# A two-layer graph kernel: its prologue rebuilt, the mean of the values moved to TensorE, and dense products between the scores and the first product

## The chip, the cores and the metric

One Trainium2 chip, one of its cores. The metric is the device time of one execution in microseconds; the median of the runs is compared. A core has TensorE (matrix products into PSUM), VectorE, ScalarE, GpSimd (called POOL in the profile) and SyncE (SP), each with a queue of its own that is worked off in order. They wait for each other through semaphores. Transfers are issued from the queues of SP, ScalarE and POOL.

## The reference

```python
def reference(x, adj, a, w1, w2, w3, bias):          # x 8192x128, adj 8192x8192 of 0 and 1
    h = maximum(layernorm(x), 0)
    e = leaky_relu(h @ a[:128] + (h @ a[128:]).T, 0.01)
    att = softmax(where(adj > 0, e, -9e15), axis=1)  # a row without neighbours: the mean of all h
    x = x + att @ h
    h = maximum(layernorm(x), 0)
    x = x + (adj == 1) @ (h @ w1) + (adj == 2) @ (h @ w2) + (adj == 3) @ (h @ w3) + bias
    return x
```

The layer normalisation subtracts the mean of a row and divides by the root of its variance plus 1e-5. The adjacency matrix holds only 0 and 1 with the inputs at hand, so only the product with `w1` counts; a general path stands ready for other matrices.

## The kernel before

The rows of x are 64 tiles of 128 rows (`NT`), grouped into 8 chunks of 8 tiles (`NLC`, `LC`) and 16 groups of 4 tiles (`NCH`, `CH`). The fast path, `fast_layers`, has these parts.

**Prologue.** SP loads x chunk by chunk into `h` (the tile `values`). For each chunk VectorE takes statistics of 8 tiles (L1242, L1245) and adds the epsilon (L1247), ScalarE takes the root (L965), VectorE makes the reciprocal and the shift (L1254, L1256), and ScalarE then normalises with a relu tile by tile (L971). The scores h·a1 and h·a2 of a group of tiles are made in one of two ways. For the groups in `BY_PE` TensorE transposes four tiles (L1481), ScalarE copies them to `hT` (L980), and TensorE multiplies them by the two columns of `aw` (L1489). For the six groups in `BY_DVE` VectorE multiplies by rows of a, spread over all partitions (`dot`, L1226), and sums (L1230). POOL keeps a running sum of the tiles in `total` (L1049, L1052), from which the mean for rows without neighbours is made; between two additions it issues loads of the adjacency matrix (L1031).

Then comes a short chain, from the scores to the first product. VectorE takes the largest score and the largest negated one for each partition (L1272 to L1275), TensorE transposes them (L1493), VectorE takes their maximum (L1277) and splits it (L1279), TensorE spreads it (L1496), VectorE bounds the exponents (L1283 to L1287), ScalarE takes three exponentials (L982 to L984), and VectorE makes `pair` and from it `ranks` (L1292 to L1301). TensorE transposes the ranks (L1501, L1504), and ScalarE and VectorE copy one half each into `rise` (L987, L1308). ScalarE weighs the values of each tile by the exponential, into `ef` as f16 and into `h` (L930, L932), and VectorE makes the remainders (`value_tails`, L1235).

**Stages 0 to 7.** The 8192 rows of the result are 8 blocks of 1024 (`NB`, `WB`), one to a stage. A stage has 32 units (`UB`). A unit is two tiles of neighbours against the 1024 rows: VectorE makes 2 mask tiles of 128x1024 (`masks`, L1105) from the loaded bytes in `a8`, and TensorE takes 2 x 8 x 3 = 48 products of 129 columns (`weigh`, L1392 to L1396), the 129th column being the denominator. There are three mask buffers (`MASKS`), so VectorE may be up to three units ahead. At place 2 of the next stage VectorE finishes the block (`finish`, L1133 to L1152) and at place 4 it measures it (`measure`, L1158 to L1163). Later stages also do part of the second layer inside the units (`add_near`, L1414).

**Order of the loads.** POOL issues the adjacency matrix in 256 loads (`load`, 256 KB each as bytes), with at most 12 in flight (`FLIGHT`) and 36 kept (`KEPT`). SP stores most of them in a scratch for the last phase (L850), after the store of the row of ranks. The order of ScalarE's queue is written out by hand; in it `rise_for(1)` waits for that store before the values of the fourth part are weighed.

**Last phase.** The rest of the second layer is multiplied from the scratch (`part_of`, L1442).

## Time and profile before

| what | value |
|---|---|
| median of 3 runs | 1272.05 us (1270.35 to 1272.07) |
| the profiled execution's own time | 1272.37 us |
| its span, from the first to the last instruction | 1269.2 us |
| TensorE busy | 1215.7 us, 96% of the span |
| VectorE busy | 934.6 us, 74% |
| POOL and ScalarE busy | 165.5 and 131.0 us |

The span is 3.2 us shorter than the time of the same execution. Shares of busy time are means over all stages. Times in the rows below are us from the span's start unless marked ns.

### The profile page before, as it was taken

What the parts mean: (1) busy time and instruction counts of PE and PEld (TensorE: products, weight loads), DVE (VectorE), ACT (ScalarE), POOL (GpSimd) and SP (SyncE); (2) the same over time, 40 slices, a digit from 0 to 9 for tenths busy, and PEclk for the clock granted to TensorE, in tenths of its full rate; (3) what the DMA queues carried; (4) which work ended last, traced back from release to release, by engine and by line L of the source; (5) the groups of instructions that cost most, each with busy time, mean ns of one, the idle gap of its engine ahead of it and who ended that gap; (6) DMA issues with size and microseconds to landing.
All of it is one profiled execution on the core that took longest, in us unless ns stands there. A gap on an engine that the chain in (4) does not pass through costs nothing.

```text
span 1269.2 us, 33378 instructions
## 1 busy us (share of the span) xinstructions
PE 1215.7 (96%) x14728; PEld 967.5 (76%) x14728; DVE 934.6 (74%) x1279; ACT 131.0 (10%) x336; POOL 165.5 (13%) x284
## 2 busy tenths in 40 slices
PE   3589989999999999999999999999999999999997
PEld 3589989989988898888888888888888554444443
DVE  7799998898889779777977796778766544463322
ACT  5574011001001000100010001000100100000000
POOL 5431111111111111111111111100000000000000
PEclk9999999999999999999999999999999999999999
DMA  9999999999999999999999998741100572963402
GB/s 197 108 148 166 167 182 175 167 190 175 169 186 173 154 142 169 150 133 135 162 135 111 98 120 88 68 42 52 35 35 2 183 282 82 364 233 133 169 31 68
DMA packets 105750, 177.05 MB, mean 139 GB/s; under 512 B 8592, under 2 KB 41424, under 8 KB 105600
## 3 DMA queue, kind: packets, MB, share of 16 engines
q0 software_dynamic: 38992, 75.19, 55.7%
q1 hardware_dynamic: 39504, 79.74, 18.2%
q10 hardware_dynamic: 27104, 19.93, 5.1%
q8 instruction: 118, 1.93, 0.6%
q14 instruction: 32, 0.26, 0.1%
HBM read 326.31 MB, written 49.84 MB: 296 GB/s over the span
## 4 chain that ended last, share of the span: by engine, by line
PE 75%; DVE 2%; issue 0%; ACT 0%; DVEq 0%
PE fp_bank L1442 18%; PE fp_bank L1414 14%; PE fp_bank L1394 14%; PE fp_bank L1392 13%; PE fp_bank L1396 13%; DVE fp_seen L1125 1%; PE fp_bank L1432 1%; PE fp_bank L1468 1%; PE fp_bank L1424 0%; DVE fp_both L1105 0%; DVE fp_xin L1147 0%; DVE fp_xin L1152 0%; DVE fp_ef L1363 0%; ACT fp_values L923 0%; DVE fp_ef L1368 0%
## 5 line engine op out<-in xcount | busy, mean ns | idle before, releaser
L1105 DVE SCALAR_TENSOR_TENSOR fp_both<-fp_rise,fp_ranks,fp_a 128x1024 f32<-128x1024 f32 x512 | 631.4, 1282 | 155.6 <-issue 154.4
L1392 PE MATMUL fp_bank<-fp_ef,fp_both 128*128 128x129 f16 x4096 | 716.3, 220 | 9.4 <-DVE fp_both L1105 5.7
L1394 PE MATMUL fp_bank<-fp_ef,fp_both 128*128 128x129 f16 x4096 | 716.7, 223 | 0.0
L1396 PE MATMUL fp_bank<-fp_ef,fp_both 128*128 128x129 f16 x4096 | 716.1, 219 | 0.0
L1392 PEld LDWEIGHTS fp_bank<-fp_ef,fp_both 128*128 128x128 f16 x4096 | 397.7, 97 | 24.5 <-issue 11.4
L1394 PEld LDWEIGHTS fp_bank<-fp_ef,fp_both 128*128 128x128 f16 x4096 | 400.1, 98 | 13.1
L1396 PEld LDWEIGHTS fp_bank<-fp_ef,fp_both 128*128 128x128 f16 x4096 | 408.8, 100 | 0.0
L1031 POOL DMA_DIRECT2D fp_a<-in_adjG x256 | 135.7, 531 | 659.2 <-DMA fp_a<-in_adjG 216.1
L1414 PE MATMUL fp_bank<-fp_a,fp_values 128*128 128x512 fp8e4 x896 | 211.6, 379 | 0.0
L1442 PE MATMUL fp_bank<-fp_a,fp_values 128*128 128x512 fp8e4 x832 | 184.4, 381 | 0.0
L1442 PEld LDWEIGHTS fp_bank<-fp_a,fp_values 128*128 128x128 f16 x832 | 81.5, 98 | 95.0 <-issue 1.1
L1414 PEld LDWEIGHTS fp_bank<-fp_a,fp_values 128*128 128x128 f16 x896 | 83.1, 98 | 79.3
L1125 DVE SCALAR_TENSOR_TENSOR fp_seen<-fp_a,fp_seen 128x1024 int32<-128x1024 int32 x52 | 63.7, 1225 | 50.5 <-DMA fp_a<-a_scratch 48.7
L1114 DVE SCALAR_TENSOR_TENSOR fp_seen<-fp_a,fp_seen 128x512 int32<-128x512 int32 x112 | 76.8, 686 | 0.0
L1442 PE MATMUL fp_bank<-fp_both,fp_values 128*128 128x512 fp8e4 x320 | 72.8, 381 | 0.0
L1442 PEld LDWEIGHTS fp_bank<-fp_both,fp_values 128*128 128x128 f16 x320 | 31.6, 99 | 38.4 <-issue 1.1
L894 ACT ACTIVATE fp_part<-fp_bank,fp_bcol,fp_unscale 128x512 f32<-128x512 f32 x14 | 10.1, 773 | 386.4 <-PE fp_bank L1414 386.4
L1125 DVE SCALAR_TENSOR_TENSOR fp_seen<-fp_both,fp_seen 128x1024 int32<-128x1024 int32 x20 | 24.5, 1225 | 21.2 <-DMA fp_both<-a_scratch 20.3
L907 ACT ACTIVATE fp_tmp<-fp_xin,fp_shift,fp_rstd 128x128 f32<-128x128 f32 x64 | 25.5, 482 | 122.9 <-DVE fp_shift L1169 122.9
L1075 POOL DMA_DIRECT2D fp_ef<-x_scratch x2 | 3.4, 1712 | 242.5 <-DMA x_scratch<-fp_xin 166.7
L1363 DVE SCALAR_TENSOR_TENSOR fp_ef<-fp_bank,fp_unscale,fp_a 128x512 f32<-128x512 f32 x14 | 10.4, 750 | 32.3 <-PE fp_bank L1442 32.3
L1481 PE MATMUL fp_bank<-top_ident,fp_values 128*128 128x128 f32 x40 | 10.9, 429 | 16.7 <-ACT fp_values L971 16.7
(112 smaller groups left out, 405.6 us busy)
## 6 DMA issues: line engine op xcount, KB each, us to landing
fp_a<-in_adjG POOLq DMA_DIRECT2D x256, 256.0 KB, 36.0
a_scratch<-fp_a SPq DMA_DIRECT2D x144, 256.0 KB, 30.0
fp_a<-a_scratch SPq DMA_DIRECT2D x52, 512.0 KB, 6.0
fp_both<-a_scratch SPq DMA_DIRECT2D x20, 512.0 KB, 6.7
fp_values<-in_x SPq DMA_DIRECT2D x8, 512.0 KB, 7.9
fp_xin<-in_x ACTq DMA_DIRECT2D x8, 512.0 KB, 26.6
x_scratch<-fp_xin ACTq DMA_DIRECT2D x8, 512.0 KB, 26.7
fp_ef<-x_scratch POOLq DMA_DIRECT2D x2, 2048.0 KB, 18.5
```

Of the source, the lines that this page charges most:

```text
L907: nc.scalar.activation(tmp[:, t, :], xin[:, t, :], ACT.Relu, bias=shift[:, t:t + 1], scale=rstd[:, t:t + 1]).then_inc(normed, 1)
L1031: pool.dma_start(a8[:, n % KEPT, :].bitcast(U8), adjG[i * NG + p // 2, :, p % 2 * 2:p % 2 * 2 + 2, :].rearrange("p t w -> p (t w)")).then_ ...
L1105: nc.vector.scalar_tensor_tensor(out=both[:, n % MASKS, jj, :, :].rearrange("p w k -> p (w k)").bitcast(F32), in0=rise[:, i % 2, :], scala ...
L1114: nc.vector.scalar_tensor_tensor(out=seen[:, 0:UNIT // 4], in0=a8[:, n % KEPT, :].bitcast(I32), scalar=OTHER_BITS, in1=seen[:, 0:UNIT // 4 ...
L1125: nc.vector.scalar_tensor_tensor(out=seen[:, :], in0=again[f % SLOTS][:, i % H, :, :].rearrange("p j w -> p (j w)") .bitcast(I32), scalar= ...
L1392: nc.tensor.matmul(acc(i, t), hi, ef[:, j, 0, :], start=fresh, stop=False, skip_group_check=True)
L1394: nc.tensor.matmul(acc(i, t), hi, ef[:, j, 1, :], start=False, stop=False, skip_group_check=True)
L1396: last = nc.tensor.matmul(acc(i, t), lo, ef[:, j, 0, :], start=False, stop=False, skip_group_check=True)
L1414: last = nc.tensor.matmul(near(half), vw[:, j, k, :], a8[:, n % KEPT, at:at + 512], start=(first and jj == 0 and k == 0), stop=False, skip ...
L1432: last = nc.tensor.matmul(side(i, k)[:, q * P:(q + 1) * P], hT[:, k, q * P:(q + 1) * P], wt[:, :], start=True, stop=True)
L1442: last = nc.tensor.matmul(chunk(c), vw[:, g * GT + jj, k2, :], again[f % SLOTS][:, k, jj, half * 512:(half + 1) * 512], start=(fresh and j ...
L1468: last = nc.tensor.transpose(chunk(c)[:, t * P:(t + 1) * P], oT[:, c, t * P:(t + 1) * P], ident[:, :])
```

## The change

The two orders and their constants are new: `BY_DVE` has five groups instead of six, so TensorE scores eleven. ScalarE no longer waits for the root: it only subtracts the mean and takes the relu (`eased`), since the factor 1/std can be applied later. The root of all 64 variances is taken once, after the statistics. The scores are multiplied by 1/std together; `h` gets the column std instead of ones, and the factors of the values carry 1/std. The last 8 tiles are centred by VectorE.

POOL's running sum is gone. Instead TensorE adds, in each unit of stage 0, four products with two columns: the weighted values against `backs`, the reciprocal of the weights in two f16 parts. In stage 1 the sum is spread and becomes `mean_h`, and the first `finish` moves from place 2 to 4, its `measure` from 4 to 5.

The chain is shorter: one maximum instead of two, no split, no scaling of the ranks. The negative maximum is taken with the maxima of the weights, later. Both halves of `rise` are copied by ScalarE, and the first mask tile of unit 0 is made in two halves. ScalarE fetches the first rows of x (`fetch(0)`) after these copies instead of at the start.

Thirteen dense products of 512 columns that nobody reads (`busy`) stand between the scores and the first product, in four places: 4, 1, 6 and 2. The diff, cut to its core:

```diff
-BY_DVE = (2, 5, 7, 10, 13, 15)
+BY_DVE = (3, 6, 9, 14, 15)
+NEASED = 14
+DVE_ORDER = [("stats", 0), ("stats", 1), ("stats", 2), ("stats", 3), ("dot", 3), ("stats", 4), ("stats", 5), ("dot", 6),
+             ("stats", 6), ("dot", 9), ("stats", 7)]
+BUSY = (4, 1, 6, 2)
...
 # ScalarE
-                fetch(0)
-                for c in range(NLC + 2):
-                    if c < NLC:
-                        act.wait_ge(biased0, c + 1)
-                        nc.scalar.activation(std0[:, span(c)], var0[:, span(c)], ACT.Sqrt).then_inc(rooted0, 1)
...
+                act.dma_start(rise[:, 1, 0:2 * D], a_rows.partition_broadcast(P)).then_inc(across_in, 16)
+                act.wait_ge(warmed, 1)
+                nc.scalar.activation(warm[:, :], warm[:, :], ACT.Sqrt).then_inc(warmed, 1)
+                for k in range(NEASED):
+                    act.wait_ge(centred0, k // KC + 1)
+                    for t in range(k * CH, (k + 1) * CH):
+                        nc.scalar.activation(h[:, t, 0:D], h[:, t, 0:D], ACT.Relu, bias=away[:, t:t + 1]
+                                             ).then_inc(eased, 1)
+                    if k >= 2 and k - 2 in BY_PE:
+                        transfer(k - 2)
+                transfer(NEASED - 2)
+                act.wait_ge(biased0, 1)
+                nc.scalar.activation(std0[:, :], var0[:, :], ACT.Sqrt).then_inc(rooted0, 1)
+                transfer(NEASED - 1)
...
+                for k in range(2):
+                    act.wait_ge(risen, k + 1)
+                    nc.scalar.activation(rise[:, 0, k * 512:(k + 1) * 512], bank[:, 4 + k, :], ACT.Copy
+                                         ).then_inc(rise_out, 1)
+                fetch(0)
...
 # POOL
+                nc.gpsimd.memset(seen[:, :], 0).then_inc(unseen, 1)
-                for c in range(NLC):
-                    pool.wait_ge(normed0, (c + 1) * LC)
...
-                        nc.gpsimd.tensor_tensor(total[:, :, :], total[:, :, :], now, ALU.add).then_inc(totalled, 1)
-                    for n in range(4 * c, 4 * c + 4):
-                        load(n)
+                for n in range(KEPT):
                     load(n)
...
 # VectorE
+                for what, k in DVE_ORDER:
+                    if what == "stats":
+                        stats_of(k)
+                    else:
+                        dot(k)
+                nc.vector.tensor_scalar(var0[:, :], mv0[:, :, 1], EPS, None, ALU.add).then_inc(biased0, 1)
+                for t in range(NEASED * CH, NT):
+                    nc.vector.tensor_scalar(h[:, t, 0:D], h[:, t, 0:D], mv0[:, t, 0:1], 0.0, ALU.subtract,
+                                            ALU.max).then_inc(eased_late, 1)
+                dot(NEASED)
+                dve.wait_ge(rooted0, 1)
+                nc.vector.reciprocal(rstd0[:, :], std0[:, :]).then_inc(inverted0, 1)
+                nc.vector.tensor_copy(h[:, :, D], std0[:, :]).then_inc(columned, 1)
+                dot(NCH - 1)
...
+                value_tails(0)
+                weight_ends()
+                nc.vector.reciprocal(back[:, :], src[:, :]).then_inc(backed, 1)
...
+                        if n == 0 and jj == 0:
+                            for k in range(2):
+                                at = slice(k * 512, (k + 1) * 512)
+                                dve.wait_ge(rise_out, k + 1)
+                                nc.vector.scalar_tensor_tensor(
...
-                        if pos == MASKS - 1:
+                        if pos == (4 if i == 1 else MASKS - 1):
                             finish(i - 1)
-                        if pos == 4:
+                        if pos == (5 if i == 1 else 4):
                             measure(i - 1)
...
 # TensorE
+                        if i == 0:
+                            if n == 0 and jj == 0:
+                                pe.wait_ge(backed, 3)
+                            for k in range(2):
+                                last = nc.tensor.matmul(bank[:, 7, 0:2], ef[:, j, k, 0:D], backs[:, j, :],
+                                                        start=(pos == 0 and jj == 0 and k == 0), stop=False,
+                                                        skip_group_check=True)
...
+                def busy(times, at):
+                    for _ in range(times):
+                        nc.tensor.matmul(bank[:, at, :], dense[:, 0:P], dense[:, :], start=True, stop=True)
...
+                busy(BUSY[0], 0)
+                pe.wait_ge(ended0, 2)
+                nc.tensor.transpose(bank[0:1, 6, 0:P], most[:, :], ident[:, :]).then_inc(crossed, 1)
+                busy(BUSY[1], 0)
                 pe.wait_ge(ended0, 3)
+                pe.wait_ge(wide_one, 1)
+                nc.tensor.matmul(bank[:, 7, 0:1], ones[:, :], rowmax[:, :], start=True, stop=True).then_inc(spread, 1)
+                busy(BUSY[2], 0)
+                pe.wait_ge(paired, 4)
...
+                busy(BUSY[3], 0)
```

## Rows read from the trace of the kernel before

**Rows 1.** The page: TensorE's granted clock in 40 slices, tenths of full speed
```profile
PEclk9999999999999999999999999999999999999999
```

**Rows 2.** Sums by stretch: busy by engine (instructions), clock, DMA share, GB/s
```profile
12.60:66.70 54.10, 30.63 (x132) 26.85 (x132) 44.82 (x157) 37.66 (x103) 34.75 (x43) 1.00 1.08 131
66.70:72.20 5.50, 5.45 (x51) 5.48 (x52) 5.50 (x6) 4.24 (x15) 1.05 (x2) 1.00 1.07 107
72.20:158.60 86.40, 86.38 (x1494) 86.22 (x1492) 83.91 (x77) 28.29 (x96) 18.97 (x30) 1.00 1.06 166
```

**Rows 3.** Timeline of VectorE in stage 0: start, length, what
```profile
85.06 1.25 DVE L1235 TENSOR_TENSOR fp_ef<-fp_values,fp_ef 128x1032 f16<-128x1032 f32 x1 [1.78 <-ACT fp_values L932]
...
95.81 1.22 DVE L1235 TENSOR_TENSOR fp_ef<-fp_values,fp_ef 128x1032 f16<-128x1032 f32 x1
...
106.52 1.22 DVE L1235 TENSOR_TENSOR fp_ef<-fp_values,fp_ef 128x1032 f16<-128x1032 f32 x1
```

**Rows 4.** Timeline of ScalarE after the wait for the row of ranks
```profile
80.22 0.41 ACT L930 ACTIVATE fp_ef<-fp_values,fp_srcs 128x129 f16<-128x129 f32 x1 [9.29 <-DMA rise_scratch<-fp_row]
```

**Rows 5.** Timeline of the prologue: statistics, a dot, TensorE's group, ScalarE's turn
```profile
6.28 1.64 DVE L1242 BATCH_NORM_STATS2 fp_stats<-fp_values 128x6 f32<-128x128 f32 x8 [6.28 <-DMA fp_values<-in_x]
7.84 0.62 DVE L1245 BATCH_NORM_AGGREGATE fp_mv<-fp_stats 128x2 f32<-128x6 f32 x8
...
12.27 0.28 POOL L1038 TENSOR_SCALAR_AFFINE_SELECT top_ident<-top_ident 128x128 f32<-128x128 f32 x1 [10.06 <-issue]
...
21.30 0.90 PEld L1481 LDWEIGHTS fp_bank<-top_ident,fp_values 128*128 128x128 f32 x4
...
22.41 1.22 DVE L1226 TENSOR_TENSOR fp_tmp<-fp_values,fp_rise 128x1024 f32<-128x1024 f32 x1
...
23.76 0.90 PEld L1481 LDWEIGHTS fp_bank<-top_ident,fp_values 128*128 128x128 f32 x4
...
24.80 1.64 DVE L1242 BATCH_NORM_STATS2 fp_stats<-fp_values 128x6 f32<-128x128 f32 x8
...
45.51 0.57 ACT L980 ACTIVATE fp_hT<-fp_bank 128x512 f32<-128x512 f32 x1
...
45.99 3.18 ACT L971 ACTIVATE fp_values<-fp_values,fp_shift,fp_rstd 128x128 f32<-128x128 f32 x8
```

**Rows 6.** Timeline: an operation of VectorE beside POOL's addition
```profile
27.32 2.81 DVE L1256 SCALAR_TENSOR_TENSOR fp_shift<-fp_mv,fp_rstd 128x8 f32<-128x8 f32 x1
...
27.87 2.22 POOL L1052 TENSOR_TENSOR fp_part<-fp_part,fp_values 128x1024 f32<-128x1024 f32 x1
```

**Rows 7.** Timeline of the chain from the maximum to the first masks
```profile
56.63 0.37 PE L1493 MATMUL fp_bank<-top_ident,fp_ends 128*2 128x128 f32 x1 [3.36 <-DVE fp_ends L1275]
...
60.98 1.97 PE L1501 MATMUL fp_bank<-top_ident,fp_ranks 128*128 128x128 f32 x8 [2.77 <-DVE fp_ranks L1301]
...
63.87 2.78 DVE L1105 SCALAR_TENSOR_TENSOR fp_both<-fp_rise,fp_ranks,fp_a 128x1024 f32<-128x1024 f32 x2 [0.19 <-DVE fp_rise L1308]
```

**Rows 8.** First weight loads (timeline), and the two-column score products (groups by line)
```profile
66.72 0.11 PEld L1392 LDWEIGHTS fp_bank<-fp_ef,fp_both 128*128 128x128 f16 x1 [4.01 <-issue]
66.76 0.10 PEld L1394 LDWEIGHTS fp_bank<-fp_ef,fp_both 128*128 128x128 f16 x1
...
L1489 PE MATMUL fp_bank<-fp_aw,fp_hT 128*128 128x2 f32 x80 | 18.0, 349 | 9.1 <-ACT fp_hT L980 9.0
```

**Rows 9.** Timeline around the first finish, VectorE and TensorE
```profile
166.10 4.86 DVE L1105 SCALAR_TENSOR_TENSOR fp_both<-fp_rise,fp_ranks,fp_a 128x1024 f32<-128x1024 f32 x4
...
168.72 0.22 PE L1392 MATMUL fp_bank<-fp_ef,fp_both 128*128 128x129 f16 x1 [1.78 <-DVE fp_both L1105]
...
170.88 1.64 DVE L1158 BATCH_NORM_STATS2 fp_stats<-fp_xin 128x6 f32<-128x128 f32 x8
...
173.24 14.45 DVE L1105 SCALAR_TENSOR_TENSOR fp_both<-fp_rise,fp_ranks,fp_a 128x1024 f32<-128x1024 f32 x12
```

**Rows 10.** Groups by line, 0 to 66.7 us: the adjacency loads
```profile
L1031 POOL DMA_DIRECT2D fp_a<-in_adjG x30 | 16.2, 550 | 16.1 <-DMA fp_a<-in_adjG 16.1
```

More of the change, by code:

```diff
@@ L806, in fast_layers @@
         product = tmp[:, :, :].rearrange("p (k t) d -> p k t d", k=2)
-        total = part[:, :, :].rearrange("p k w -> p (k w)").rearrange("p (t d) -> p t d", d=D)
         flat = rise_row.rearrange("t p -> (t p)")
@@ L1104, in masks @@
                         j = 2 * p + jj
+                        if n == 0 and jj == 0:
[3 more added lines that the diff above has]
+                                nc.vector.scalar_tensor_tensor(
+                                    out=both[:, 0, 0, at, :].rearrange("p w k -> p (w k)").bitcast(F32),
+                                    in0=rise[:, 0, at], scalar=ranks[:, 1, j:j + 1], in1=a8[:, 0, at].bitcast(U8),
+                                    op0=ALU.max, op1=ALU.mult).then_inc(masks_ready if k else half_ready, 1)
+                            continue
                         nc.vector.scalar_tensor_tensor(
@@ new lines, in stats_of @@
+                def stats_of(c):
+                    dve.wait_ge(loaded[c], 16)
+                    for t in range(c * LC, (c + 1) * LC):
+                        nc.vector.bn_stats(out=stats0[:, t, :], in_=h[:, t, 0:D]).then_inc(counted0, 1)
+                    for t in range(c * LC, (c + 1) * LC):
+                        dve.wait_ge(counted0, t + 1)
+                        nc.vector.bn_aggr(out=mv0[:, t, :], in_=stats0[:, t, :]).then_inc(averaged0, 1)
+                    dve.wait_ge(averaged0, (c + 1) * LC)
+                    nc.vector.tensor_scalar(away[:, span(c)], mv0[:, span(c), 0], -1.0, None,
+                                            ALU.mult).then_inc(centred0, 1)
@@ L1510, in _ @@
                         pe.wait_ge(tailed, 3 + n // 4)
-                    if i == 0 and pos == 18:
-                        pe.wait_ge(totalled, NLC + 2)
-                        pe.wait_ge(topped0, 1)
-                        for t in range(2):
-                            last = nc.tensor.matmul(bank[:, 7, 0:D], nth[:, :], total[:, t, :], start=(t == 0),
-                                                    stop=(t == 1))
-                        last.then_inc(meant, 1)
                     if i == 1 and pos == 0:
```

202 lines of the change are left out of this document (88 added, 114 removed).

## The prediction

> **What bounds the kernel now.** I read the page first. TensorE is busy 96% of the span (the table above), and its clock row stays at 9 all the way [rows 1]. A share over 1269 us mixes stages, so I then read the stretch sums [rows 2]. From 12.6 to 66.7 us TensorE is busy 30.6 of 54.1 us: this is the prologue, and nothing of the large product runs in it. From 66.7 to 72.2 us it runs 51 products, 0.108 us each. From 72.2 to 158.6 us it runs 1494 in 86.4 us, 0.0578 us each, without a gap. The reader is to see two things. The end of the prologue moves everything behind it, because after it TensorE has no slack to give back. And the first products take twice the later time per product: 129 columns in 0.108 us is the 1.2 GHz level, in 0.0578 us the 2.4 GHz level, though the throttle row says 1.00 in both stretches. That row does not show this change of level; spacing does.
>
> VectorE is a second limit, close behind. It builds four units of masks plus one part of value tails in 106.52 - 95.81 = 10.71 us, 2.68 us a unit [rows 3]. TensorE takes 48 x 0.0578 = 2.77 us a unit. In the first seven units VectorE is the slower one: it starts cold on values, and at 85.06 it stands 1.78 us for ScalarE's weighted values [rows 3]. ScalarE had stood 9.29 us for the store of the row of ranks, which sits ahead of those values in its queue [rows 4]. So unit 7's masks, at 86.24 + 2.4 = 88.7 us, reach TensorE just as it becomes free (units 0 to 6 need 0.108 x 51 and then 0.0578 x 285 from 66.75, which is 88.7). From unit 7 on TensorE sets the pace: 25 units x 2.77 = 69 us brings stage 0 to its end at about 158.6.
>
> **The change, step by step.** *VectorE's front.* One chunk of statistics is eight BN_STATS, 6.28 to 7.84 us or 1.56 until the next group starts [rows 5], eight aggregates 0.65, and now one small multiply, about 0.08 of issue: 2.29 us. A dot is 24.80 - 22.41 = 2.39 us [rows 5]. Gone from this engine: the reciprocal and shift of each chunk, the memset of the seen words, and the weight maxima. Gone too is the stall beside POOL's running total: an operation on 128x8 took 2.81 us and ended just as POOL's 2.22 us add did [rows 6]. From 6.28 us (first chunk landed [rows 5]): 8 x 2.29 + 3 x 2.39 + 0.4 for the first dot's wait = 32.2 us; then variance 0.1, eight late centrings of 0.2, two dots 4.8, reciprocal and column copy 0.35: 39.1 us. The centring passes are new on VectorE; 0.2 each is my estimate from neighbouring 128x128 operations.
>
> The Trainium skill, SBUF — State Buffer, on the port pair that VectorE and GpSimd share, says that it is locked for a whole instruction and the loser fully blocks. By that rule the stalls vanish with POOL's adds, and the trace agrees: the long operation and the add end together [rows 6]. The sum above already leaves them out.
>
> *ScalarE's front.* Eight tiles take 3.18 us, 3.07 to the next operation's start, and a transfer 45.99 - 45.51 = 0.48 [rows 5]. 56 tiles x 0.384 + 11 transfers x 0.48 + small = 27 us. It starts when the first chunk's means are ready (8.7), without the round trip through the root, and eases the last tile at about 34.5 us. It is not the bound.
>
> *TensorE's front.* One group of four (transposes and scores) takes 23.76 - 21.30 = 2.46 us [rows 5]; 11 groups now instead of 10. The first can't start before the identity at 12.27 + 0.28 = 12.6 [rows 5]. Following the hand-overs with ScalarE, the second group's scores begin near 16.2, and ten more groups at 2.5 end at 41.2 us. This is later than VectorE's 39.1, so the last take is at 41.3, the scaling by the reciprocal and the maximum end at 42.0. Before, the same point was 56.6 [rows 7]: 14.6 us earlier.
>
> *The chain between.* Four dense products of 512 columns at the 1.2 GHz level are 4 x 0.43 = 1.7 us: 41.2 to 42.9. They hold up the transposed maximum by 0.9 us; at the 2.4 GHz level (0.85 us in all) they would hold up nothing. The one product behind it hides under the row maximum. Transposed maximum to transposed ranks was 60.98 - 56.63 = 4.35 us [rows 7]; gone from it are the split, the second bound of the rise, one wait of ScalarE for both bounds, and the scaling of the ranks, 0.9 us together, but six dense products (2.6 us) now end about where the ranks are ready, so I take 3.7: ranks at 46.6. From there to the last mask of unit 0 it was 63.87 + 2.78 - 60.98 = 5.7 us [rows 7]. Now both copies go over ScalarE (2 x 0.6), and VectorE does value tails, weight maxima (five small operations, 1.2 us) and the reciprocal pair (0.6) while it waits, then two halves: the first product at 49.6, unit 0's masks complete at 51.4. Before: 66.65. The shift is 15.2 us.
>
> *Given back at once.* ScalarE's second copy and the fetch of the first rows (issued later now) put its first 14 value tiles at about 58.0 us, where VectorE would want them at 57.1: 0.9 us. Shift at unit 3 and after: 14.3 us. ScalarE's wait for the row of ranks [rows 4] has the same place relative to unit 2, so it moves along.
>
> *The dense products as a warm-up.* The first 51 products lost 51 x 0.05 = 2.5 us at the lower level. But they were followed by VectorE's 1.78 us wait, and units 1 to 6 must be waited for again: unit 7's masks come at 88.7 - 14.3 = 74.4. TensorE at 2.9 us a unit is through unit 6 at 73.5 even if it starts cold. So I price the warm-up at nothing; its cover is VectorE. Were VectorE not the limit there, it would be worth up to 2.5 us.
>
> *The mean by TensorE.* Four more products of 2 columns in each of 32 units, 128, each with its own 128x128 f16 weight load. No row shows such a pair. Below: two f16 loads with nothing ahead start 0.04 us apart at the lower level [rows 8], so 0.02 to 0.04. Above: if a load takes as long as a 129-column product, 0.058. The f32 two-column products, 0.225 each at the lower level [rows 8], have two f32 loads' worth in each record and bound it from far above. I take 0.032, nearest the back-to-back loads: 0.13 us a unit, TensorE 2.90 a unit. It is still the slower engine beside VectorE's 2.68, so all of it counts from unit 7: 25 x 0.13 = 3.3 us. At 0.058 it is 5.8, at 0.02 it is 2.0. In the seven units before it is hidden by VectorE.
>
> [...]
>
> *First finish.* It moves from place 2 to place 4 of stage 1, straight before the measure at 5. Before, VectorE's finish left TensorE idle for 1.78 us at 168.72, and the measure took 173.24 - 170.88 = 2.36 us [rows 9]. With two units between them VectorE rebuilt 2 x (2.77 - 2.40) us of lead; with one it rebuilds 0.37 us less, and the copy of the mean and its wait add 0.3 in front of the finish: 0.7 us, rounded up with the mean's one product to 0.8.
>
> *Transfers.* Mask loads are no limit: 30 were issued by 66.7 [rows 10], at most 12 in flight, so 18 had landed. POOL's loads no longer wait for tiles and start near 15 instead of 16; at 107 GB/s [rows 2] one lands every 2.45 us, so about 11 have landed at 49.6, and each later unit takes 2.9. With the stores beside them a load takes longer, but 11 units are over 30 us of lead. The x chunks share the engines with the first loads only at their end, 18 to 21 us, where VectorE is at chunk 3 or 4.
>
> **Sum.** -14.3 + 3.3 + 0.8 = -10.2 us. The profiled execution took 1272.37 us (span 1269.2, 3.2 around it), the median is 1272.05, so the two differ by 0.3. 1272.05 - 10.2 = about 1262.
>
> **Rivals.** A: *The prologue shortens less, or the small products cost a whole load each.* TensorE's groups and ScalarE's transfers interlock, and my hand-overs assume no slips; three slips of 1 us, or 0.058 a product (+2.5), give 1265 to 1270. For it: every wait in a chain of six engine changes is a chance to slip. Against: VectorE has 2 us of slack there. At its far end stands a load of 0.107 us, about the time of two 129-column products [rows 2]: 25 x 4 x 0.107 = 10.7 us, 1269; I give that 3%, inside A. This is what the Trainium skill's LDWEIGHTS section (TensorE: Matmul & The Clock Gate) would make of it.
>
> B: *More gain.* The identity comes early, the dense products reach the higher level before the transposes, and the small products cost under 0.02: -14.3 - 1.5 + 2 + 0.4 gives about 1258.5, at the outside 1256.
>
> C: *Slower.* The two-column products are not overlapped with the stream at all and cost what the f32 ones do, 0.22 us: from unit 7 on 100 x 0.22 = 22 us, result 1272 - 13.5 + 22 = 1280.5. It decides at 13.5 / 100 = 0.135 us a product. For it: the nearest two-column row has this price. Against: that row is f32 at the lower level.
>
> D: *The change doesn't reach the end of stage 0*, because loads or the row of ranks become the limit: 1271 to 1273. The lead above speaks against it.
>
> **Chances.** Forecast (1258 to 1265) 65%, A 18%, B 8%, C 5%, D 4%. Holding 8 in 10: 1257 to 1268. A measurement of this kernel tells about 0.2% (2.5 us) from no change: faster 0.92, within 0.03, slower 0.05.
>
> **What would show it.** First product near 49.6 us (43 to 47 would say that TensorE's groups were not the limit, over 52 that they slip). Spacing 0.108 or 0.058 us in the first unit, with little effect on unit 7, whose masks should be ready at about 74.4. Units 8 to 31 spaced 2.90 us. End of stage 0 near 147.6, and all later spacings unchanged. TensorE's first gap in stage 1 at unit 37 instead of 35. Wrong would be made of: a spacing over 3.0 us in stage 0, VectorE waiting for mask loads, or a VectorE stall beside POOL that remains.

## The result, and the profile after

Changed kernel: 1257.98 us, median of 20 executions (1255.51 to 1276.6). Kernel before: 1271.51 us, median of 20 (1269.8 to 1272.66). The ratio is 0.9898, with a 95% interval of 0.989 to 0.9906: faster by 13.5 us, where 10.2 were forecast. The profiled execution took 1258.44 us around a span of 1256.7; the execution of before took 1272.37 around 1269.2. So 12.5 us of the difference lie inside the span, and about 1.4 outside it.

About one execution in four of the changed kernel and its variants takes some 6 to 8 us more at the same granted clock (here 1264.0 and 1264.4, and once 1276.6, of 20), so variants are compared first by marks inside their profiled executions. The kernels whose front is the same (after, e3, e5, e7, e11) start the first product at 49.26 to 49.55 us, so a mark of one execution is good to about 0.3 us.

I read the clock row of the page first, and then sums by stretch; their columns are those of [rows 2]. The first fence is the page of the changed kernel, the second the stretches.

```profile
PEclk9999999999999999999999999999999999999999
```

```profile
13.50:49.55 36.05, 34.36 (x157) 30.28 (x158) 32.34 (x142) 24.95 (x73) 14.41 (x27) 1.00 1.08 134
...
73.52:145.20 71.68, 71.68 (x1301) 71.68 (x1301) 69.43 (x64) 19.66 (x68) 16.09 (x23) 1.00 1.06 170
145.20:247.50 102.30, 98.64 (x1598) 94.53 (x1596) 89.75 (x113) 8.59 (x16) 15.83 (x30) 1.00 1.06 174
247.50:984.40 736.90, 734.32 (x10227) 631.42 (x10225) 583.22 (x740) 43.83 (x90) 91.33 (x173) 1.00 0.82 118
```

The clock row is the same as in [rows 1] and tells nothing. The prologue from the identity to the first product is 36.1 us long instead of 54.1 [rows 2], and TensorE is busy 34.4 of it, the dense products included. The plainer comparison ends at the last scores (first the kernel before, then the changed one):

```profile
12.55:53.27 40.72, 27.48 (x120) 24.54 (x120) 35.10 (x133) 31.35 (x81) 29.29 (x37) 1.00 1.09 139
...
13.48:41.01 27.53, 27.43 (x133) 27.19 (x134) 26.58 (x119) 20.56 (x58) 12.69 (x24) 1.00 1.09 142
```

TensorE's busy time is the same, 27.4 us, though it scores one group more; its idle time falls from 13.2 us to 0.1. What TensorE waited for is gone, and that is the whole of this stretch's gain. Stage 0 from unit 7 on has no idle time of TensorE, at 1301 products. From 247.5 to 984.4 the work is what it was, us for us, so whatever the front gained by 247.5 stays.

The starts of the stages (unit 0, 32, 64, the last product phase, and the end) tell where the time went:

| | unit 0 | unit 7's masks ready | unit 32 | unit 64 | last phase | end of span |
|---|---|---|---|---|---|---|
| before | 66.8 | 88.7 | 158.5 | 260.1 | 997.0 | 1269.2 |
| after | 49.6 | 73.4 | 145.2 | 247.5 | 984.4 | 1256.7 |
| difference | -17.2 | -15.3 | -13.3 | -12.6 | -12.6 | -12.5 |

The timeline of the prologue's front, which answers to [rows 5]:

```profile
7.25 1.65 DVE L1256 BATCH_NORM_STATS2 fp_stats<-fp_values 128x6 f32<-128x128 f32 x8 [5.81 <-DMA fp_values<-in_x]
...
9.55 1.64 DVE L1256 BATCH_NORM_STATS2 fp_stats<-fp_values 128x6 f32<-128x128 f32 x8
...
11.84 1.64 DVE L1256 BATCH_NORM_STATS2 fp_stats<-fp_values 128x6 f32<-128x128 f32 x8
...
13.20 0.28 POOL L1052 TENSOR_SCALAR_AFFINE_SELECT top_ident<-top_ident 128x128 f32<-128x128 f32 x1 [10.99 <-issue]
...
16.63 1.23 DVE L1241 TENSOR_TENSOR fp_tmp<-fp_values,fp_rise 128x1024 f32<-128x1024 f32 x1
...
19.03 1.64 DVE L1256 BATCH_NORM_STATS2 fp_stats<-fp_values 128x6 f32<-128x128 f32 x8
...
19.32 0.90 PEld L1518 LDWEIGHTS fp_bank<-top_ident,fp_values 128*128 128x128 f32 x4
...
21.77 0.90 PEld L1518 LDWEIGHTS fp_bank<-top_ident,fp_values 128*128 128x128 f32 x4
```

A chunk of statistics is 9.55 to 11.84, 2.29 us, a dot with its sum 16.63 to 19.03, 2.40, a TensorE group 19.32 to 21.77, 2.45. All three are the forecast's. The first chunk came 1.0 us and the identity 0.9 us later than in the execution of before.

The chain from the last scores to the first product (it answers to [rows 7] and [rows 8]):

```profile
40.86 1.87 PE L1506 MATMUL fp_bank<-fp_dense 128*128 128x512 f16 x4
...
41.38 0.29 DVE L1289 TENSOR_TENSOR fp_hc<-fp_raw,fp_rstd 128x128 f32<-128x128 f32 x1 [0.17 <-DVE fp_raw L1229]
...
41.71 0.22 DVE L1292 TENSOR_REDUCE fp_most<-fp_hc 128x1 f32<-128x64 f32 x1
...
42.52 0.42 PE L1531 MATMUL fp_bank<-top_ident,fp_most 128*1 128x128 f32 x1
...
43.83 2.69 PE L1506 MATMUL fp_bank<-fp_dense 128*128 128x512 f16 x6
...
46.36 1.04 PE L1541 MATMUL fp_bank<-top_ident,fp_pair 128*128 128x128 f32 x8
...
48.70 1.41 DVE L1106 SCALAR_TENSOR_TENSOR fp_both<-fp_rise,fp_pair,fp_a 128x512 f32<-128x512 f32 x2
...
49.55 0.22 PE L1417 MATMUL fp_bank<-fp_ef,fp_both 128*128 128x129 f16 x1 [1.62 <-issue]
...
49.61 0.22 PE L1419 MATMUL fp_bank<-fp_ef,fp_both 128*128 128x129 f16 x1
```

The maximum is there at 41.93 and its transpose ends at 42.94; between them stands the rest of four dense products. Eight transposes of ranks then take 1.04 us where they took 1.97 [rows 7], and the first products start 0.06 us apart instead of 0.108 [rows 2]: after the dense products TensorE is at the 2.4 GHz level, which it did not reach before until 51 products were through.

What stands at unit 7 and at the first finish (answers to [rows 3, 4] and [rows 9]):

```profile
64.91 0.41 ACT L937 ACTIVATE fp_ef<-fp_values,fp_srcs 128x129 f16<-128x129 f32 x1 [8.63 <-DMA rise_scratch<-fp_row]
...
69.75 1.23 DVE L1250 TENSOR_TENSOR fp_ef<-fp_values,fp_ef 128x1032 f16<-128x1032 f32 x1 [1.81 <-ACT fp_values L939]
...
73.52 0.22 PE L1417 MATMUL fp_bank<-fp_ef,fp_both 128*128 128x129 f16 x1 [1.01 <-DVE fp_both L1111]
...
161.28 0.22 PE L1417 MATMUL fp_bank<-fp_ef,fp_both 128*128 128x129 f16 x1 [1.83 <-DVE fp_both L1111]
...
166.04 0.22 PE L1417 MATMUL fp_bank<-fp_ef,fp_both 128*128 128x129 f16 x1 [1.83 <-DVE fp_both L1111]
```

ScalarE stands 8.63 us for the row of ranks, VectorE 1.81 us for ScalarE's values, and TensorE 1.01 us for unit 7's masks; before, it arrived just as those masks did. The early 2.4 GHz level is not what makes this wait: without the dense products (e1 below) it is 1.06 us. Unit 0 now starts on half of its masks, 1.76 us before the rest is there (49.55 and 51.31). The 28 small products of the mean in units 0 to 6 take some 0.7 of that at e3's price, and about 1.05 us is left. What the early level saves goes into other waits for masks, which the kernel before does not have: 0.25 us inside unit 0, 1.19 before unit 1 (54.14) and 0.78 before unit 3 (60.91); in e1 only 0.14 before unit 3 is left of these three.

### The profile page after: what moved, and what is told of

Its sections match the earlier page's. It is cut to its first block, busy times and chain, and to the rows that moved or that the text cites. A ratio compares the mean times of both kernels' runs of the same rounds, so it can differ in the third digit from the quotient of the medians.

```text
span 1256.7 us, 33636 instructions
## 1 busy us (share of the span) xinstructions
PE 1220.4 (97%) x14879; PEld 971.6 (77%) x14879; DVE 925.8 (74%) x1273; ACT 123.3 (10%) x324; POOL 148.6 (12%) x273
## 4 chain that ended last, share of the span: by engine, by line
PE 76%; DVE 2%; issue 0%; ACT 0%; DVEq 0%
PE fp_bank L1474 19%; PE fp_bank L1446 15%; PE fp_bank L1419 14%; PE fp_bank L1417 13%; PE fp_bank L1421 13%; DVE fp_seen L1131 1%; PE fp_bank L1464 1%; PE fp_bank L1500 1%; PE fp_bank L1456 0%; DVE fp_both L1111 0%; DVE fp_xin L1153 0%; DVE fp_xin L1158 0%; DVE fp_ef L1381 0%; ACT fp_values L931 0%; DVE fp_ef L1386 0%
## 5 line engine op out<-in xcount | busy, mean ns | idle before, releaser
L1111 DVE SCALAR_TENSOR_TENSOR fp_both<-fp_rise,fp_pair,fp_a 128x1024 f32<-128x1024 f32 x511 | 630.4, 1280 | 157.1 <-issue 155.7
L1419 PEld LDWEIGHTS fp_bank<-fp_ef,fp_both 128*128 128x128 f16 x4096 | 399.2, 97 | 13.1
L937 ACT ACTIVATE fp_ef<-fp_values,fp_srcs 128x129 f16<-128x129 f32 x64 | 25.1, 391 | 8.6 <-DMA rise_scratch<-fp_row 8.6
```

Of the source, the lines that this page charges most:

```text
L937: nc.scalar.activation(ef[:, t, 0, :], h[:, t, :], ACT.Copy, scale=srcs[:, t:t + 1]).then_inc(headed, 1)
L1111: nc.vector.scalar_tensor_tensor(out=both[:, n % MASKS, jj, :, :].rearrange("p w k -> p (w k)").bitcast(F32), in0=rise[:, i % 2, :], scala ...
L1419: nc.tensor.matmul(acc(i, t), hi, ef[:, j, 1, :], start=False, stop=False, skip_group_check=True)
```

## The experiments

**Dense products.** One variant leaves them out, one puts them into the kernel before at the matching places.

```diff
# e1_no_dense, on the changed kernel
-BUSY = (4, 1, 6, 2)
+BUSY = (0, 0, 0, 0)
# e2_before_dense, on the kernel before
+                def busy(times, at):
+                    for _ in range(times):
+                        nc.tensor.matmul(bank[:, at, :], dense[:, 0:P], dense[:, :], start=True, stop=True)
```

> The changed kernel without its 13 dense products. Theory (VectorE covers the cold start): the first unit's products run at the 1.2 GHz level, 0.108 us apart, but unit 7's masks come at the same time as in the changed kernel (73.4 us) within 0.5 us, TensorE is waiting for them, and the time is 1258 +- 1 us. Rival (the warm-up is part of the gain): TensorE is still behind at unit 7 and the time is 1.5 to 2.5 us longer.

> The kernel before with the same 13 dense products at the same four places, nothing else. Theory: products of unit 0 at 0.058 us from the start, but unit 7 starts when its masks are ready at 88.7 us (TensorE was there at 88.85), so 0.1 to 0.3 us is gained at most, and if the dense products delay the chain as much is lost: 1271.5 +- 1 us. Rival: the whole cold loss of 2.5 us comes back, 1269 us.

Without them: 1257.88 us (five executions), ratio 0.9921 (0.9892 to 0.9949), span 1255.4. Timeline and stretch of that kernel:

```profile
41.76 0.37 PE L1531 MATMUL fp_bank<-top_ident,fp_most 128*1 128x128 f32 x1 [0.98 <-DVE fp_most L1292]
...
45.21 1.97 PE L1541 MATMUL fp_bank<-top_ident,fp_pair 128*128 128x128 f32 x8 [2.12 <-DVE fp_pair L1312]
...
72.73 0.22 PE L1417 MATMUL fp_bank<-fp_ef,fp_both 128*128 128x129 f16 x1 [1.06 <-DVE fp_both L1111]
```

```profile
48.67:53.90 5.23, 5.23 (x51) 5.23 (x52) 5.23 (x7) 5.23 (x19) 1.06 (x2) 1.00 1.07 116
```

The transposed maximum starts 0.76 us earlier and the rank transposes 1.15; these take 1.97 us again, but VectorE comes to the first masks earlier all the same, since its own operations ahead of them start earlier, and the first product is at 48.67, 0.9 us ahead (0.6 against the earliest of the kernels with the same front, 49.26). The first 51 products cost 5.23 us, 0.103 each, and it does not matter: TensorE waits at unit 7 for masks all the same (1.06 us), and those are 0.8 us earlier than with the dense products. Unit 32 starts at 144.4 instead of 145.2. Here the dense products cost 0.8 us (0.6 at the least, by the scatter of the marks) and give nothing.

Added to the kernel before: 1270.06 us (ten executions), ratio 0.9992 (0.9983 to 1.0002). The first 13 products of unit 0 start 0.057 us apart, the next 31 0.108: the dense products had brought the 2.4 GHz level, and it fell back inside unit 0, after TensorE had stood 2.53 us before it. The granted clock of that stretch says it:

```profile
67.50:70.50 3.00, 3.00 (x31) 3.00 (x29) 3.00 (x4) 3.00 (x12) 0.53 (x1) 0.50 1.04 104
```

What was saved, TensorE waits for unit 7's masks (1.01 us). Unit 7 starts at 88.80 (88.85 before), unit 64 at 260.1 in both. Up to there nothing is gained.

**The mean by TensorE.** The two-column products are issued for the first tile only, so most of the mean that the first finish uses is missing.

```diff
# e3_no_mean_products, on the changed kernel
-                        if i == 0:
+                        if n == 0 and jj == 0:
```

> The changed kernel, with the two-column products of the mean kept for the first tile of unit 0 alone (the mean for rows without neighbours is then not that of all values). In the changed kernel a unit of stage 0 takes 2.87 us instead of 2.77. Theory: spacing of units back to 2.77, and 25 units from unit 7 on give 2.5 us: 1255.5 us. Rival (the price of a load is part of VectorE's pace, or the products hide in waits): under 1 us.

1258.41 us (four executions, two of them long), ratio 0.991 (0.9882 to 0.9938), span 1252.6. From unit 7 to unit 32:

```profile
73.38:142.50 69.12, 69.12 (x1200) 69.12 (x1201) 68.66 (x64) 19.67 (x68) 18.49 (x22) 1.00 1.06 170
```

69.12 us against 71.68 in the changed kernel: 2.56 us for 101 products, 0.025 us each, load included. TensorE stays without a gap in both. My working took 0.032. Two of the four executions are long, so the median can't show the 2.5 us that were expected; the profiled one took 1254.25 us.

**POOL's running total alone.** The kernel before without POOL's seven additions (its total is then that of the first chunk, so the mean is wrong by the rest).

```diff
# e4_before_no_pool_sum, on the kernel before
-                        nc.gpsimd.tensor_tensor(total[:, :, :], total[:, :, :], now, ALU.add).then_inc(totalled, 1)
+                        pool.sem_inc(totalled, 1)
```

> The kernel before with POOL's seven additions of the running sum left out (its semaphore is still counted up, so loads go at the same points; the mean is then not that of all values). Theory: the stretched small operations of VectorE fall to 0.17 to 0.2 us, and the prologue ends 3 to 5 us earlier: 1267 to 1269 us. Rival: the stretches lie beside other waits, the last group of scores comes at the same time and nothing is gained (1271.5), so that all of the shift belongs to the late root and the new order.

1267.8 us (eight executions), ratio 0.9973 (0.9962 to 0.9984). Its timeline:

```profile
21.06 0.17 DVE L1256 SCALAR_TENSOR_TENSOR fp_shift<-fp_mv,fp_rstd 128x8 f32<-128x8 f32 x1
...
61.18 0.27 PE L1392 MATMUL fp_bank<-fp_ef,fp_both 128*128 128x129 f16 x1 [3.29 <-issue]
...
80.88 11.15 DVE L1105 SCALAR_TENSOR_TENSOR fp_both<-fp_rise,fp_ranks,fp_a 128x1024 f32<-128x1024 f32 x8
...
84.13 3.23 POOL L1061 TENSOR_TENSOR fp_part<-fp_part 128x512 f32<-128x512 f32 x2
```

The 128x8 operation that took 2.81 us beside the addition [rows 6] takes 0.17. The seven additions together were worth 5.6 us at the first product (61.18 for 66.75) and 5.3 at unit 7's masks (83.35 for 88.70). One part comes back: POOL's two remaining additions ran from 81.5 to 85.2 us in the kernel before, in good part beside VectorE's wait for values; now they meet its masks, and eight of these take 11.15 us instead of 9.64. Unit 32 starts at 154.3, 4.2 us earlier. Up to the last scores TensorE's idle time falls from 13.2 to 9.5 us in this kernel, so the additions explain 3.8 of the 13.1 us of idle time that the changed kernel loses.

**The first finish.** The measure of stage 1 goes from place 5 to place 6.

```diff
# e5_measure_at_6, on the changed kernel
-                        if pos == (5 if i == 1 else 4):
+                        if pos == (6 if i == 1 else 4):
```

> The changed kernel with the first measure at place 6 of stage 1 instead of 5, so that a unit lies between finish and measure more. Theory (the moved finish costs 0.7 us because VectorE has no unit in which to rebuild its lead): TensorE's second gap, 2.0 us before unit 38 in the changed kernel, becomes 1.6 us before unit 39, 0.4 us shorter in all, stage 1 at 101.9 instead of 102.3 us. Rival (the order of the two doesn't matter, the gaps only add up): stage 1 stays at 102.3.

1256.37 us (four executions), ratio 0.9908 (0.9882 to 0.9934), span 1254.3. TensorE's waits in stage 1:

```profile
161.13 0.22 PE L1417 MATMUL fp_bank<-fp_ef,fp_both 128*128 128x129 f16 x1 [1.82 <-DVE fp_both L1111]
...
168.29 0.22 PE L1417 MATMUL fp_bank<-fp_ef,fp_both 128*128 128x129 f16 x1 [1.45 <-DVE fp_both L1111]
```

The first wait is the same, the second 1.45 instead of 1.83 us: one unit more between the two is 0.38 us of lead. Stage 1 is 102.0 us long instead of 102.3; in the kernel before it was 101.7. These lengths repeat to 0.01 us in every trace: 101.65 to 101.66 in the five with the old order, 102.34 to 102.35 in the six with the measure at 5, 101.95 to 101.96 in the three with it at 6. The other 0.3 us is on TensorE: unit 33 takes 3.04 us instead of 2.76, for the mean's two products (L1557). The rest of this span's difference lies in the last phase, which varies (below).

**What sits in VectorE's and ScalarE's queues.** Two parts of the prologue were moved behind the first units, on the changed kernel: the five weight maxima after the masks of place 8, and ScalarE's spreading of the next row of ranks, with its wait of 8.63 us, from value part 3 to part 6.

```diff
# e6_ends_later
                 value_tails(0)
-                weight_ends()
...
+                    if i == 0 and pos == 8:
+                        weight_ends()
# e7_rise_later
-                    if q == 3:
+                    if q == 6:
                         rise_for(1)
```

> The changed kernel with the five small operations of the maxima of the weights (1.0 us on VectorE) moved from ahead of the first masks to after the masks of unit 8. Theory (VectorE's own work ahead of the first masks sets the first product, not the copies of the ranks): first product 0.9 to 1.0 us earlier; part is lost at unit 2, where the weighted values of ScalarE come at 56.2, so unit 7 and the end are 0.6 to 0.7 us earlier. Rival (the copies of rise set it): nothing.

> The changed kernel with ScalarE's wait for the stored row of ranks put behind the seventh part of the values instead of the fourth. Theory: VectorE no longer stands before unit 7 (masks ready at 71.6 instead of 73.4), TensorE is then the limit there, at 72.4, and the end is 1.1 us earlier. Rival (a shift on VectorE of 1.8 us passes on whole): 1.8 us; other rival (the values are late anyway): 0.

> The three edits together (measure at 6, weight maxima after unit 8, wait for the row of ranks later). Theory: unit 3 0.6 to 0.7 us earlier, from there TensorE sets the pace at 2.87 us a unit, unit 7 at 71.7 (1.8 us earlier), stage 1 0.4 us shorter: 2.2 us in all, 1255.8 us. If the three gains simply added: 2.2 us too; if they hide each other: the largest alone, 1.1.

| | first product | unit 7's masks ready | unit 32 | unit 64 | span | median us (n) | ratio, interval |
|---|---|---|---|---|---|---|---|
| after | 49.6 | 73.4 | 145.2 | 247.5 | 1256.7 | 1257.98 (20) | 0.9898, 0.989 to 0.9906 |
| e6 | 48.4 | 72.4 | 144.5 | 246.7 | 1255.7 | 1257.48 (4) | 0.9913, 0.9891 to 0.9934 |
| e7 | 49.4 | 71.4 | 143.9 | 246.2 | 1255.1 | 1256.99 (4) | 0.9908, 0.9885 to 0.9932 |
| e8, both and e5 | 48.0 | 70.2 | 142.8 | 244.7 | 1253.5 | 1256.91 (6) | 0.9907, 0.9884 to 0.9931 |

VectorE in e7, around unit 7:

```profile
67.74 1.22 DVE L1250 TENSOR_TENSOR fp_ef<-fp_values,fp_ef 128x1032 f16<-128x1032 f32 x1
...
68.88 9.64 DVE L1111 SCALAR_TENSOR_TENSOR fp_both<-fp_rise,fp_pair,fp_a 128x1024 f32<-128x1024 f32 x8
```

VectorE's 1.81 us wait is gone, so its masks of unit 7 are ready 2.0 us earlier, and TensorE starts the unit without a wait at 72.24 instead of 73.52. It is worth 1.3 us, because TensorE is then the limit; after its wait before unit 3 it has none up to the first finish. In e6 the first product comes 0.8 to 1.1 us earlier, as expected, so VectorE's own small operations ahead of the first masks set it, not the copies of the ranks (done at 48.08 in the changed kernel, where the masks start at 48.70). Together the three bring unit 64 2.8 us forward, where 2.2 were expected. The medians cannot tell these kernels apart, the marks can.

**Why nothing came of the dense products in the kernel before.** If VectorE covers the cold start, the removal of its wait should uncover it.

```diff
# e9_before_dense_rise_later: e2 with e7's edit
# e10_before_rise_later: the kernel before with e7's edit, and
+                nc.vector.memset(dense[:, :], 1.0).then_inc(dense_ready, 1)
```

> The kernel before with the 13 dense products and with ScalarE's wait for the stored row of ranks put behind the seventh part of the values. Theory: this takes VectorE's stand ahead of unit 7 away, and only now do the dense products pay: TensorE starts unit 3 at 76.6 and unit 7 at 87.6 us instead of 88.8, the end 1.2 us earlier than with the dense products alone. Rival (the dense products bring nothing even then): unit 7 stays at 88.7.

> The kernel before with that wait put later but without dense products (the tile for them is filled by VectorE at the start and used by nobody). Theory: TensorE starts unit 3 at 77.6 and is itself the limit, so unit 7 starts at 88.7 instead of 88.85 and 0.1 to 0.2 us is gained: neither edit helps alone. Beside this, the time minus the span, 3.2 us in the kernel before and 1.6 with dense products: if VectorE's one more instruction makes it, it is 1.6 here; if TensorE's 13 more make it, 3.2.

e9: 1269.43 us (ten), ratio 0.9997 (0.9985 to 1.0009); e10: 1271.17 us (ten), ratio 1.0 (0.9991 to 1.0009). Unit 7 starts at 88.21 in e9 and 87.78 in e10, 88.85 before, and in both its masks are ready 1.3 us or more before that, so TensorE is the limit there. TensorE in e9, then two stretches of it:

```profile
60.93 1.27 PE L1513 MATMUL fp_bank<-top_ident,fp_ranks 128*128 128x128 f32 x8
...
62.15 0.59 PE L1478 MATMUL fp_bank<-fp_dense 128*128 128x512 f16 x2
66.50 0.27 PE L1396 MATMUL fp_bank<-fp_ef,fp_both 128*128 128x129 f16 x1 [3.75 <-issue]
```

```profile
62.80:66.50 3.70, 0.00 (x1) 0.03 (x2) 3.51 (x4) 3.70 (x14) 2.33 (x3) 0.76 1.06 106
66.50:71.60 5.10, 5.10 (x48) 5.10 (x49) 5.10 (x6) 5.10 (x19) 1.05 (x2) 0.50 1.08 108
```

The test missed. The dense products did bring the 2.4 GHz level: the rank transposes take 1.27 us for 1.97, and the last two dense products 0.59 for 1.04 in e2. But then TensorE stands 3.75 us before unit 0, the granted clock falls in that stretch, and unit 0 runs at 0.50, 0.107 us a product. So there was no warm start left to uncover. In the changed kernel TensorE stands only 1.62 us there (in e7 1.83) and unit 0 keeps the level; with 2.53 us (e2) it lost it within unit 0.

e10 gained 1.1 us at unit 7 instead of 0.1 to 0.2. Of this, 0.33 us is the first product (66.42 for 66.75), and 0.55 us is that the higher level came after 41 products instead of 52, neither of which the edit explains. From unit 2 to unit 7 e10 takes 13.81 us and the kernel before 14.00, so the edit itself is worth 0.2 us, as expected.

**Holding the stores.** My reading of the longer executions was that loads come too late when the stores of the compressed masks crowd the engines. SP holds each store until four units later.

```diff
# e11_stores_held, on the changed kernel
                         sp.wait_ge(adj_in[n % FLIGHT], in_by(n))
+                        if n < 160:
+                            sp.wait_ge(masks_ready, 2 * (n + 5))
```

> The changed kernel, where SP stores a unit's bytes (units 0 to 159) only when the masks of the unit four later are made, not as soon as they have landed. In the changed kernel the least lead of a load over its masks is 14.6 us (unit 93), in the kernel before 33.8 us, and some executions of the changed kernel take 1264 us where most take 1257. Theory (in those executions the transfers run a little slower and the lead runs out): the least lead grows to over 20 us and all executions lie within 2 us of 1257. Rival (the longer executions have another cause): the lead grows and 1 in 5 still takes 1264. Second rival: held stores delay the reuse of the buffers and the lead shrinks.

> The changed kernel with all that the runs so far spoke for: no dense products, measure at 6, maxima of the weights after unit 8, the wait for the row of ranks later, stores held. Theory: unit 0 starts 0.9 us earlier than with the three edits alone but at the 1.2 GHz level, so it ends near 53.0 and units 1 to 3 follow without waiting; unit 3 starts at 59.2 instead of 59.6, the end is 0.4 to 0.8 us earlier than with the three edits: 1254 to 1255.5 us. Rival (without the dense products TensorE is now late, since VectorE's cover is gone): 1256 to 1257.

e11: 1265.33 us (eleven executions, 1256.75 to 1270.97), ratio 0.9948 (0.9929 to 0.9968). Eight of the eleven were long. The profiled one was short, its stages as after (unit 32 at 145.0, unit 64 at 247.4), and the least lead of a load over its use went from 14.6 only to 15.6 us. The theory fell: holding the stores made the long executions more frequent. e12 has the edits of e8, e11 and no dense products: 1256.68 us (six), ratio 0.9898 (0.9879 to 0.9917), span 1253.9, unit 7's masks at 70.7, unit 32 at 143.3. That is 0.5 us behind e8 at both marks, where 0.4 to 0.8 us less were expected. ScalarE, VectorE and TensorE up to unit 3, in e8 and then in e12:

```profile
46.37 1.09 ACT L999 ACTIVATE fp_rise<-fp_bank 128x512 f32<-128x512 f32 x2 [0.62 <-PE fp_bank L1542]
...
55.68 1.23 DVE L1250 TENSOR_TENSOR fp_ef<-fp_values,fp_ef 128x1032 f16<-128x1032 f32 x1 [0.23 <-ACT fp_values L939]
...
59.64 0.22 PE L1418 MATMUL fp_bank<-fp_ef,fp_both 128*128 128x129 f16 x1 [1.09 <-DVE fp_both L1111]
```

```profile
47.30 0.60 ACT L1001 ACTIVATE fp_rise<-fp_bank 128x512 f32<-128x512 f32 x1 [0.26 <-PE fp_bank L1544]
...
56.17 1.24 DVE L1252 TENSOR_TENSOR fp_ef<-fp_values,fp_ef 128x1032 f16<-128x1032 f32 x1 [0.57 <-ACT fp_values L941]
...
60.14 0.22 PE L1420 MATMUL fp_bank<-fp_ef,fp_both 128*128 128x129 f16 x1 [1.43 <-DVE fp_both L1113]
```

Unit 0 of e12 starts as early as e8's and runs at the 1.2 GHz level for 31 products, yet that is not what costs the 0.5 us: TensorE still waits 1.43 us for the masks of unit 3, so its cold start is covered here too. The loss comes by ScalarE. The rank transposes run at the lower level, the second copy of the ranks has to wait for them, ScalarE weighs its values 0.5 us later (from 47.82 instead of 47.34), VectorE waits for these, and unit 3's masks are late by that. The held stores are not the cause: the two kernels are apart at 47.3 us, when no store has been issued in either. So the chain in the traces puts 0.5 us to the credit of the dense products here, where VectorE's list is shortened, by way of the transposes; no run has that difference alone. By the marks e8 is the best kernel of this study, 2.8 us ahead of the changed one at unit 64; its median of six executions does not show that.

## Why the prediction was right

The time fell as forecast, inside the stated range (1257 to 1268), 4 us below the 1262 given and at the very edge of the band that had 65% (1258 to 1265). The mechanism held: the front moved by what was forecast, and VectorE and the small products gave part of it back. The sizes of three terms were off, all to the same side, and one part was left out. Step by step:

- *First product at 49.6, unit 0's masks at 51.4*: 49.55 and 51.31. The steps in between held as well: VectorE's last dot 40.3 (39.1), the last scores 41.0 (41.2), maximum 41.9 (42.0), ranks at TensorE 46.0 (46.6). TensorE's chain did set the end of the scores, not VectorE or ScalarE. That its end fits is luck in part. The second group's scores began at 17.96, not 16.2, and the working then counts ten whole groups of 2.5 behind them (25 us); the last group's transposes are done before, so it is 23.1 us. From there to the first product the forecast names VectorE's work without adding it up; e6 shows that this work sets the end.
- *Shift of 15.2 at unit 0's masks, 14.3 at unit 3 and after*: 15.3 at both ends. This term was mis-sized. I had ScalarE finish its first 14 value tiles 0.9 us after VectorE wants them; ScalarE had them at 56.28, VectorE took the tails at 56.96 with no wait, and only the old wait, 1.81 for 1.78, is left [rows 3]. The forecast 0.9 us was not given back.
- *Dense products in the way*: the first four held the maximum back by 0.8 us (41.76 in e1, 42.52 here; 0.9 forecast), and the six under the ranks end at 46.52, some 0.5 us after the ranks, at the 1.2 GHz level as priced (2.69 us for six). What I had not priced is that the eight rank transposes behind them run at the 2.4 GHz level, 1.04 us for 1.97, which returns part of it.
- *Dense products worth nothing*: shown for these two kernels. Without them unit 7 comes 0.8 us earlier (e1), and in the kernel before they change nothing up to unit 64 (e2). VectorE is the cover: in e1 and in e2 TensorE waits 1.06 and 1.01 us for unit 7's masks. The forecast had TensorE through unit 6 at 73.5; it was through at 72.5, and at 71.7 in e1. e9, meant to uncover the cold start directly, did not decide, because the level was lost before unit 0. e8 against e12 shows that they can be worth 0.5 us by another way.
- *Mean by TensorE, 0.032 us a product*: 0.025 (e3), so 2.5 us instead of 3.3, inside the bounds of 0.02 and 0.058. The loads 0.04 us apart [rows 8] were the right row to read. The Trainium skill, TensorE: Matmul & The Clock Gate, puts a load of 128 columns at 107 ns in its LDWEIGHTS section. The measurement differs: a load and a product of two columns together add 25 ns to a running stream.
- *First finish, 0.8*: 0.7 by the stages (102.34 against 101.65). Half of the mechanism is that of the working: e5 gives back 0.38 us for one unit of distance, where it had 0.37. The other 0.3 is not VectorE's copy of the mean, as it says, for the first gap grew by only 0.05 (1.83 for 1.78); it is the mean's two products on TensorE in unit 33, which it had in the rounding. The first gap is at unit 37, as forecast, and the second at 38.
- *POOL and VectorE*: the stall was real and is 5.3 of the 15.3 us (e4). The other 10 come from the late root, the new order and the shorter chain, which no experiment took apart. The marks say where they lie: the maximum's transpose could start at 41.9 instead of 56.6 (e4: 51.4), so 9.4 us lie before it, where TensorE's idle time went; only 0.6 to 0.7 us lie in the chain behind it, where the dense products take back 0.8.
- *The sum.* Forecast -14.3 + 3.3 + 0.8 = -10.2. Measured in the spans -15.3 + 2.0 + 0.7 = -12.6. The 2.0 is 71.68 us from unit 7 to unit 32 less the 69.65 of before (88.85 to 158.5). It is 0.5 under e3's 2.56 because e3 runs this stretch 0.5 us faster than the kernel before did (69.12); why is not known.
- *What the sum left out*: time outside the span. It is 3.2 us in the profiled execution of before and 1.7 in that of after; about 1.4 us of the measured 13.5. I had carried it over unchanged, so that part of the gain was not foreseen, and that it came out as a gain is luck.

Rival B (more gain, about 1258.5) came nearest in size, for another reason than it gave: the identity came late and not early, the small products cost 0.025 and not under 0.02, and the higher level did come before the transposes but was worth nothing. A, C and D did not happen.

## What to carry to other kernels

Place a stretch under the engine that ends it, then ask where the next meeting of two engines is: the 17.2 us gained at the first product were 15.3 at unit 7, because VectorE, not TensorE, decided when unit 7 could start. A warm-up is worth something only if the warmed engine, or one that waits for it, is the limit in the units that follow, and only if the engine doesn't stand too long behind it: here stands up to 1.83 us kept the level, 2.53 and 3.75 lost it. And a long element-wise addition on GpSimd beside a chain of small VectorE operations is not free: seven additions cost 5.3 us here.

## What was not expected of the hardware

Time outside the span falls in two groups. It is 2.9 to 3.7 us in every execution of the three kernels with 14728 TensorE products (before, e4, e10) and 1.6 to 2.0 us in every one of those with 14741 or more (after, e1 to e3, e5 to e9, e11, e12). e10, with one more VectorE instruction and no more TensorE ones, stays in the first group. In the traces the last instruction fetches after TensorE's final branch end about 3.2 us past the span in the first group and about 2 us in the second. That the placing of TensorE's code decides it is my inference; no run isolates it. The difference itself fits e2, whose median lies 1.45 us below the kernel before while its marks up to unit 64 agree.

The last phase takes 270.3 us in e4 and 272.3 in after, with the same work. The stretches of 4 us of the two kernels, first after, then e4:

```profile
1030.00:1040.00 10.00, 6.96 (x34) 3.17 (x32) 9.63 (x10) 0.00 (x0) 0.00 (x0) 0.98 0.13 47
1040.00:1044.00 4.00, 4.00 (x13) 1.56 (x12) 0.08 (x1) 0.00 (x0) 0.00 (x0) 0.62 0.23 66
```

```profile
1044.00:1048.00 4.00, 1.32 (x9) 0.88 (x9) 3.87 (x5) 0.00 (x0) 0.00 (x0) 1.00 0.00 0
1048.00:1052.00 4.00, 4.00 (x23) 2.08 (x21) 1.24 (x3) 0.00 (x0) 0.00 (x0) 1.00 0.23 66
```

Both kernels wait about 3 us for VectorE; in after the granted clock then falls to 0.62 over 4 us and 13 products run instead of some 22, in e4 it stays at 1.00. This is worth 1.7 us or so. It goes by the execution and not by the edit: of the fourteen profiled executions e3, e4 and e5 have no such fall, and their last phase takes 270.3 to 270.8 us; the other eleven have it and take 271.6 to 272.3. So spans are compared with care here and the marks up to unit 64 carry the verdicts.

The long executions stay open. None of the 77 executions of the kernel before was one, 13 of 53 of the changed kernel and its variants were, eight of eleven with the stores held, two of ten in e9, none of ten in e2. No profile of a long one exists, so it is not known which stretch grows.

The granted clock shows a fall of TensorE's level, but not the lower level that an execution starts at. In the kernel before, the first 51 products of 129 columns start 0.108 us apart at a granted clock of 1.00 [rows 2]; in e9 the same products start 0.107 us apart at 0.50. In every trace the lower value stands only behind a stretch at the higher level. So a 1.00 ahead of the first dense stretch says nothing, and there the spacing of like products has to be read; later the clock and the spacing agree in these traces.

In all three kernels the 13 dense products brought the 2.4 GHz level before unit 0. What differs is how long TensorE stood behind them: 1.62 us in the changed kernel, which kept it, 2.53 in e2, which lost it after 13 products, 3.75 in e9, which lost it before unit 0. Length alone does not decide: behind the wait of 2.7 to 3.0 us in the last phase the level fell in eleven profiled executions and held in three. In the changed kernel the 27.5 us of scores before them, f32 transposes and products of two columns with 0.1 us of idle time in all, had not brought it.
